# The experts' stage as one block: norm, gate and choosing interleaved with the shared expert's units

### What is the reference?

```python
    x = x + _L1_xattn_ref(ctx_2048, ctx_2048, _layernorm(x, axis=-1), L1_xattn_ssm_kernel, L1_xattn_D, 8)
    x = x + _L1_ffn_ref(_layernorm(x, axis=-1), L1_ffn_gate_w, L1_ffn_w_gate, ...)

    def _L1_ffn_ref(hidden_states, gate_w, w_gate, w_up, w_down, sw_gate, sw_up, sw_down):
        H, E, K, I, IS = 256, 16, 4, 176, 176 * 2
        x = hidden_states.reshape(-1, H)
        scores = jax.nn.softmax(jnp.einsum('th,eh->te', x, gate_w), axis=-1)
        topk_w, topk_idx = jax.lax.top_k(scores, K)
        topk_w = topk_w / jnp.sum(topk_w, axis=-1, keepdims=True)
        combine = jnp.zeros((T, E)).at[jnp.arange(T)[:, None], topk_idx].add(topk_w)
        a = jax.nn.silu(jnp.einsum('th,ehi->tei', x, w_gate)) * jnp.einsum('th,ehi->tei', x, w_up)
        y = jnp.einsum('tei,eih->th', a * combine[:, :, None], w_down)
        return y + jax.nn.silu(x @ sw_gate) * (x @ sw_up) @ sw_down
```

### What was edited?

The three blocks become one. The shared expert's three tiles are now the first of the weights; their 12 units (3 tiles, 4 groups) need no combine weights, so that they have no spreading matmul and only one product on VectorE, and they are written into TensorE's order between the transposes of the norm (now in eight halves of two sequences), the gate's products and the choosing. The first block of weights is loaded and split tile by tile. All engines' instructions up to unit 20 are put in one fixed order each. On TensorE the blocks 1 to 4 are unrolled, where a loop had two passes over two blocks. In the lists of calls `turn_back` transposes the previous output, `turn_normed` the normalised rows, `root` takes the square roots, `add`, `aggregate` and `invert` are the norm on VectorE, `set_head` and `set_rest` split one piece of the weights, `soften` is the silu, `head` and `rest` split the hidden tile.

```diff
-def stage_experts(nc, gate_w, up_gate, up_value, down, rows_of, XH, XL, YT, ident, before):
+def stage_experts(nc, gate_w, up_gate, up_value, down, rows_of, X, XH, XL, YT, ident, eps):
...
-    TILES, BLOCKS = 5, 5
+    TILES, BLOCKS, SHARED = 5, 5, 3
     UNITS = NG * TILES
+    ALONE = NG * SHARED
     BH = TILES * P
     UP, VALUE, DOWN, WIDTH = 0, CH * BH, 2 * CH * BH, 2 * CH * BH + TILES * D
-    PIECES = 16
-    PW = WIDTH // PIECES
+    ORDER = [(kind, t) for part in (range(SHARED), range(SHARED, TILES)) for kind in ("up", "down") for t in part]
+    PIECES = len(ORDER)
...
+        def load_first(sp):
+            for t in range(TILES):
+                for at, source in ((UP, up_gate), (VALUE, up_value)):
+                    sp.dma_start(raw[:, at:at + CH * BH].rearrange("p (c f) -> p c f", c=CH)[:, :, t * P:(t + 1) * P],
+                                 source.rearrange("(c p) f -> p c f", p=P)[:, :, t * P:(t + 1) * P]
+                                 ).then_inc(first_in[t], 16)
+                sp.dma_start(raw[:, DOWN + t * D:DOWN + (t + 1) * D],
+                             down[t * P:(t + 1) * P, :]).then_inc(first_in[t], 16)
...
-        before((ahead_sync,))
-
-        with ExitStack() as part, nc.Block() as block:
...
+                def turn_normed(j):
+                    if j == 2:
+                        pe.wait_ge(xl_kept, 1)
+                    if j > 2:
+                        pe.wait_ge(xl_kept, j)
+                    for b in range(2):
+                        pe.wait_ge(normed, 2 * j + b + 1)
+                        for c in range(CH):
+                            at = (b * CH + c) * P
+                            last = nc.tensor.transpose(fore_bank[j][:, at:at + P],
+                                                       xn[:, j // 2 % 2, 2 * (j % 2) + b, c * P:(c + 1) * P], ident[:, :])
+                    last.then_inc(n_turned, 1)
...
+                def up(n, r, g, t, w):
+                    for bank, at, made in ((gate_bank, UP, gate_made), (value_bank, VALUE, value_made)):
+                        if made is gate_made:
+                            wait(pe, silu_made, n - 1)
+                        else:
+                            value_read(pe, n - 2)
+                        for c in range(CH):
+                            cols = slice(at + c * BH + t * P, at + c * BH + (t + 1) * P)
+                            last = product(bank[r][:, :], WH[:, w, cols], WL[:, w, cols],
+                                           XH[:, c, GB * g:GB * g + GB, :], XL[:, c, GB * g:GB * g + GB, :],
+                                           c == 0, c == CH - 1)
+                        last.then_inc(made, 1)
...
+                def up_alone(n):
+                    g, t = n // SHARED, n % SHARED
+                    if g == 0:
+                        pe.wait_ge(rest_set, ORDER.index(("up", t)) + 1)
+                    if n == 0:
+                        pe.wait_ge(gate_kept, 2)
+                        pe.wait_ge(added, 2)
+                    if n == 1:
+                        pe.wait_ge(added, 3)
+                    pe.wait_ge(xl_kept, 2 * (g + 1))
+                    up(n, n % 2, g, t, 0)
+                def project_alone(n):
+                    g, t = n // SHARED, n % SHARED
+                    if g == 0:
+                        pe.wait_ge(rest_set, ORDER.index(("down", t)) + 1)
+                    project(n, n % 2, g, 0, t, t == 0, t == SHARED - 1)
...
+                for j in range(4):
+                    turn_back(j)
+                turn_normed(0)
+                turn_normed(1)
+                turn_back(4)
+                up_alone(0)
+                turn_normed(2)
+                turn_back(5)
+                up_alone(1)
+                turn_normed(3)
+                turn_back(6)
+                up_alone(2)
+                turn_normed(4)
+                turn_back(7)
+                project_alone(0)
+                turn_normed(5)
+                up_alone(3)
+                turn_normed(6)
+                project_alone(1)
+                turn_normed(7)
+                up_alone(4)
+                gate(0)
+                gate(1)
+                project_alone(2)
+                up_alone(5)
+                gate(2)
+                gate(3)
+                project_alone(3)
+                up_alone(6)
+                turn_logits()
+                project_alone(4)
+                for n in range(7, ALONE):
+                    up_alone(n)
+                    project_alone(n - 2)
+                pe.wait_ge(blanked, 2)
+                pe.wait_ge(rest_set, PIECES)
+                pe.wait_ge(rows_set, 1)
+                for n in range(ALONE, UNITS):
+                    r, g, t = n % 2, (n - ALONE) // 2, SHARED + n % 2
+                    up(n, r, g, t, 0)
+                    if n == ALONE:
+                        turn_chosen()
+                    pe.wait_ge(parts_made, 1 if n == ALONE else NG)
+                    spread(n, r, g, t, 0)
+                    if alone(n - 2):
+                        project_alone(n - 2)
+                    else:
+                        project(n - 2, r, NG + (n - 2 - ALONE) // 2, 0, t, t == SHARED, t == TILES - 1)
...
+                for b in range(1, BLOCKS):
+                    body(b, b % 2)
...
+                act.wait_ge(gate_turned, 1)
+                nc.scalar.activation(gh[:, :, :], gate_bank[0][:, 0:CH * EXPERTS].rearrange("p (c e) -> p c e", c=CH),
+                                     ACT.Copy).then_inc(gate_kept, 1)
+                root(0)
+                set_head(act, 0, 0, 0)
+                keep_xh(0)
+                set_head(act, 0, 0, 1)
+                root(1)
+                keep_xh(1)
+                set_head(act, 0, 0, 2)
+                soften(0, 0)
+                keep_xh(2)
+                root(2)
+                set_head(act, 0, 0, 3)
+                soften(1, 1)
+                head(0, 0)
+                keep_xh(3)
+                set_head(act, 0, 0, 4)
+                soften(2, 0)
+                keep_xh(4)
+                head(1, 1)
+                root(3)
+                set_head(act, 0, 0, 5)
+                keep_xh(5)
+                soften(3, 1)
+                keep_xh(6)
+                head(2, 0)
+                keep_xh(7)
+                soften(4, 0)
+                head(3, 1)
+                set_head(act, 0, 0, 6)
+                keep_logits(0)
+                keep_logits(1)
+                keep_alone(0)
+                set_head(act, 0, 0, 7)
+                soften(5, 1)
+                keep_logits(2)
+                keep_logits(3)
+                head(4, 0)
+                set_head(act, 0, 0, 8)
+                soften(6, 0)
+                head(5, 1)
+                set_head(act, 0, 0, 9)
+                act.wait_ge(shifted, 1)
+                nc.scalar.activation(score, score, ACT.Exp).then_inc(exped, 1)
+                soften(7, 1)
+                keep_alone(1)
+                head(6, 0)
...
+                normalise(0)
+                set_rest(pool, 0, 0, 0)
+                normalise(1)
+                set_rest(pool, 0, 0, 1)
+                set_rest(pool, 0, 0, 2)
+                set_rest(pool, 0, 0, 3)
+                normalise(2)
+                rest(0, 0)
+                set_rest(pool, 0, 0, 4)
+                rest(1, 1)
+                normalise(3)
+                set_rest(pool, 0, 0, 5)
+                rest(2, 0)
+                rest(3, 1)
+                set_rest(pool, 0, 0, 6)
+                set_rest(pool, 0, 0, 7)
+                rest(4, 0)
+                set_rest(pool, 0, 0, 8)
+                rest(5, 1)
+                set_rest(pool, 0, 0, 9)
+                for n in range(6, 10):
+                    rest(n, n % 2)
+                set_rest(pool, 1, 1, 0)
+                for n in range(10, UNITS - 1):
+                    rest(n, n % 2)
+                    set_rest(pool, 1, 1, n - 9)
...
+                def hide_alone(n):
+                    r = n % 2
+                    dve.wait_ge(silu_made, n + 1)
+                    dve.wait_ge(value_made, n + 1)
+                    wait(dve, hl_made, n - 1)
+                    nc.vector.tensor_tensor(hidden[:, r, :], silu[:, r, :], value_bank[r][:, :],
+                                            ALU.mult).then_inc(hidden_made, 1)
...
+                add(0)
+                add(1)
+                aggregate(0)
+                step(nc.vector.memset(padded[:, :, EXPERTS:], UNUSED))
+                step(nc.vector.memset(chosen[:, :, :, EXPERTS:ROWS], 0.0))
+                invert(0)
+                add(2)
+                add(3)
+                aggregate(1)
+                rest_of_x(0)
+                invert(1)
+                rest_of_x(1)
+                add(4)
+                rest_of_x(2)
+                add(5)
+                aggregate(2)
+                hide_alone(0)
+                invert(2)
+                rest_of_x(3)
```

(145 more changed lines are left out.)

368 lines of the change are left out of this document (202 added, 166 removed).

### What did one profiled run look like?

How to read it: one execution, slowest core, us unless ns; L and a number is a source line. 1 busy time by engine, 2 the same in 40 slices (tenths; PEclk the granted TensorE clock), 3 DMA queues, 4 the chain that set the end, 5 groups by cost and what they waited for, 6 DMA issues and landing times. The chain is left out here.

```text
span 1677.7 us, 21057 instructions
## 1 busy us (share of the span) xinstructions
PE 1348.8 (80%) x6627; PEld 1034.2 (62%) x6628; DVE 974.3 (58%) x1447; ACT 729.8 (44%) x1592; POOL 740.8 (44%) x702
## 2 busy tenths in 40 slices
PE   3899999999999403404878999783589999999997
PEld 3788888988988302103423333462368888888886
DVE  5344444444444496787689999789453333333333
ACT  3344444444444334787666666361333333323321
POOL 2232332332321262262379888688344343434332
PEclk8999999999999756757989999996689999999999
DMA  6310120120000002000010000000110101010001
GB/s 187 90 51 11 41 51 11 40 50 0 0 0 0 1 0 91 0 0 0 14 51 0 1 0 1 1 1 1 52 51 1 52 1 52 1 51 0 0 0 50
DMA packets 36294, 42.14 MB, mean 25 GB/s; under 512 B 4880, under 2 KB 32448, under 8 KB 35968
## 3 DMA queue, kind: packets, MB, share of 16 engines
q1 hardware_dynamic: 36224, 41.30, 8.6%
HBM read 39.19 MB, written 2.10 MB: 25 GB/s over the span
## 5 line engine op out<-in xcount | busy, mean ns | idle before, releaser
L2155 POOL TENSOR_TENSOR moe_hidden_rest<-moe_hidden,moe_hidden_head 128x512 fp32r<-128x512 f32 x100 | 129.0, 1290 | 266.3 <-ACT moe_hidden_head L2126 266.3
L375 POOL TENSOR_TENSOR attn_probs<-attn_probs,attn_inverse_sums 128x512 f32<-128x512 f32 x64 | 66.6, 1040 | 352.1 <-DVE attn_inverse_sums L529 352.1
L2194 DVE TENSOR_TENSOR moe_scaled<-moe_silu,moe_value_bank 128x512 f32<-128x512 f32 x100 | 68.8, 688 | 260.9 <-PE moe_value_bank L2081 260.9
L2133 ACT ACTIVATE moe_silu<-moe_gate_bank 128x512 f32<-128x512 f32 x100 | 59.8, 598 | 297.6 <-PE moe_gate_bank L2081 297.6
L1554 POOL TENSOR_TENSOR s_u<-s_dx,s_b_rows 128x1024 f32<-128x1024 f32 x64 | 149.6, 2356 | 6.2 <-ACT s_b_rows L1511 6.2
L1594 DVE TENSOR_TENSOR_SCAN s_h<-s_decay,s_u 128x1024 f32<-128x1024 f32 x64 | 146.1, 2283 | 3.9 <-POOL s_u L1554 3.8
L1465 PE MATMUL s_y_bank<-s_hc,all_ident 128*128 128x512 f32 x256 | 127.9, 623 | 0.5 <-DVE s_hc L1603 0.5
L573 ACT ACTIVATE attn_probs<-attn_s_bank,attn_neg_max 128x128 f32<-128x128 f32 x256 | 90.4, 365 | 66.9 <-DVE attn_neg_max L522 66.9
L546 ACT ACTIVATE attn_probs_turned<-attn_t_bank 128x512 f32<-128x512 f32 x64 | 38.2, 597 | 165.8 <-PE attn_t_bank L413 165.8
L515 DVE TENSOR_SCALAR attn_keys<-attn_k_bank,attn_bk 128x512 f32<-128x512 f32 x64 | 48.1, 751 | 72.2 <-PE attn_k_bank L394 72.2
L522 DVE TENSOR_REDUCE attn_neg_max<-attn_s_bank 128x4 f32<-128x512 f32 x64 | 44.3, 692 | 65.8 <-PE attn_s_bank L459 64.1
(11 more groups left out here) (322 smaller groups left out, 3894.1 us busy)
## 6 DMA issues: line engine op xcount, KB each, us to landing
moe_raw<-in_moe_gate SPq DMA_DIRECT2D x5, 640.0 KB, 4.1
moe_raw<-in_moe_value SPq DMA_DIRECT2D x5, 640.0 KB, 5.2
moe_raw<-in_moe_down SPq DMA_DIRECT2D x5, 640.0 KB, 7.4
all_x<-in_x SPq DMA_DIRECT2D x4, 512.0 KB, 5.6
all_y<-in_ctx SPq DMA_DIRECT2D x1, 2048.0 KB, 13.3
attn_codes<-in_L_attn_wq_codes SPq DMA_DIRECT2D x8, 256.0 KB, 2.6
attn_scales<-in_L_attn_wq_scales SPq DMA_DIRECT2D x32, 64.0 KB, 3.3
attn_codes<-in_L_attn_wk_codes SPq DMA_DIRECT2D x8, 256.0 KB, 3.8
```

The costliest lines, as they stand in the source:

```text
L375: nc.gpsimd.tensor_tensor(PR[:, j, :, :], PR[:, j, :, :], RS[:, j, :].unsqueeze(2).to_broadcast([P, GB, T]), ALU.mult).then_inc(probs_made, 1)
L2155: nc.gpsimd.tensor_tensor(HL[:, r, :], hidden[:, r, :], HH[:, r, :].bitcast(F32), ALU.subtract).then_inc(hl_made, 1)
L2194: nc.vector.tensor_tensor(scaled[:, r, :], silu[:, r, :], value_bank[r][:, :], ALU.mult).then_inc(scaled_made, 1)
```

### What were the times without the change?

| what | before |
|---|---|
| time, median of 3 runs (lowest to highest) | 1677.77 us (1677.14 to 1681.47) |
| the profiled execution: time, span | 1679.52 us, 1677.7 us |
| PE / DVE / ACT / POOL busy over the span | 80% / 58% / 44% / 44% |
| norm, gate and choosing, first to last | 1173.8 to 1226.7 us |
| the 100 units, first matmul to last projection | 1227.3 to about 1666 us |

### Faster or slower?

Run time went down by 1.2%.

The changed kernel takes 1658.14 us, the median of four runs (1655.18 to 1659.70), against 1677.81 us of the kernel before (1677.14 to 1681.47): a ratio of 0.9876, with a 95% interval of 0.9856 to 0.9896, so 19.7 us less. Part of that is not the change's.

The account below looks back on a forecast made before the run. TensorE bounds the units, nothing the 56 us ahead. From 1187, 436 us of units and about 14 left over end at 1637, not 1666; 29 us less about 4 became 26: 1652 us, 8 in 10 between 1643 and 1663.

Parts of the forecast that it names:

- the interleaving: Units of the TensorE-bound second stretch fill holes of the 56 us ahead, where TensorE is busy 27.10 us; 26 us less expected.
- The first unit: Start of the shared units in the merged stage: forecast at 1187 us, where the sum of TensorE's work begins.
- What is left of norm, gate and choosing: TensorE's work left after the first unit starts: 17.6 us at full clock, some 4 done by then, so about 14.
- The end: End of the units: 1637 instead of 1666, 29 us earlier; about 4 us set against it, 26 us less expected.
- The danger: First 12 units: helpers' steps queue in fixed orders, a unit takes twice 4.4 us, adding 53 us, about 1702; slower 0.04.
- The total of TensorE's work hardly alters. A unit takes 438/100 = 4.4 us.: TensorE's units: total work nearly unchanged at 4.4 us each; 12 shared units lose one matmul in 19, 2.7 us in all.
- may give back 1 or 2 us: TensorE's loop over blocks: unrolling it may give back 1 or 2 us.

### Why was the prediction right in its sum and wrong in one term?

**The main cause of the gain is the interleaving, as predicted.** The prediction was that units of the second stretch, in which TensorE is the limit, would fill holes of the 56 us before it, in which TensorE was busy only 27.10 us at a mean clock of 0.65. It is now busy 51.19 us of them at 0.86. With everything of the change kept except the interleaving, the kernel took 1678.96 us, as long as the kernel before (ratio 1.000 [0.999, 1.001]); with it, 1658.14 us: 20.8 us less, and 20.4 us less in the traces, if one counts from the end of the sublayers ahead, whose code is the same, to the end of the execution (504.4 and 484.0 us; 505.1 in the kernel before). Merging three blocks into one, the other order of the weights and the unrolled loop thus gained nothing in sum, in a run that also has the longer step of a unit told of below. With the old step put back the changed kernel takes 476.5 us of that kind, 28.6 less than the kernel before, which leaves an estimate of 8 us for the merging beside the 20.4; no run shows the merging at the old step by itself.

**The first unit** was put at 1187 us; it began at 1182.68, as its first operands were there. Of these 4.3 us, 3.2 are the earlier end of the sublayers ahead in that execution; counted from there the forecast was 14.4 us and the measured start 13.3, so the term was right within about 1 us.

**What is left of norm, gate and choosing** was put at 14 us of TensorE, with 4 us for half clock and unfilled holes, less 2.7 us for the 12 spreading matmuls that go: 15.3 us. From the first silu of a unit to the silu of unit 20 the kernel after takes 14.4 us longer than the one before. The holes left are 3.4 us over 74 us, and the first 5.3 us of units ran at a granted clock of 0.54. With the 1.0 us that the first unit loses from its first matmul to its silu it is 15.4, of which about 1 is the longer step. So that term was right.

**The end** was forecast some 26 us earlier. In the two traces the units end 25.0 us earlier, but that is in part luck: 3.2 of it lie ahead of the stage. Counted from there the units end 21.8 us earlier and the span 21.1, and the medians differ by 19.7. So the change gave about 5 us less than forecast; the pace of the units, below, cost 7.5 us in the traces.

**The danger, that fixed orders make a unit of the first twelve take twice its time, did not come.** From silu to silu the first twelve take 62.2 us, 5.2 us each, with the norm's and the gate's matmuls in them, and no wait of TensorE in the mixed stretch is longer than 1.4 us once units run.

**The step that failed: "The total of TensorE's work hardly alters. A unit takes 438/100 = 4.4 us."** The number of matmuls hardly altered, but their pace did. (The 4.4 us is a window over the count of units, with the filling, the emptying and the wait for the next stage in it; it is nearly the same on both sides of the sum and did no harm.) A unit took 4.307 us before and 4.387 us after, with the same 19 matmuls and TensorE at full clock. The cause lies in a side effect of the change that the prediction did not look at: merging the blocks puts the norm's and the gate's tiles in the same SBUF space as the units' working tiles, and so moves `hidden_head` and `hidden_rest`, which the projection's matmuls read, to other starts (a remainder of 480 bytes instead of 416 when divided by 512). With nothing altered but 448 unused bytes ahead of these two tiles, which puts them back to 416, the changed kernel took 1651.75 us (ratio 0.9838 [0.9822, 0.9854], a step of 4.307 us): 6.4 us of expected gain had gone there (7.5 us in the traces). The unchanged kernel, with 64 unused bytes ahead of the same tiles, lost as much: 1685.79 us against 1679.33. Without this loss the prediction of 1652 us would have met the time; with it the time is 6 us above it, within the range.

**Unrolling TensorE's loop "may give back 1 or 2 us": wrong cause.** About 2 us did come back at the ends of blocks, where a unit of the kernel before takes 0.7 us more. But with the loop alone unrolled the kernel took 1677.93 us, and these units still took 4.9 instead of 4.31 us. In the merged kernel with all units behind the choosing the 0.7 us are gone as in the changed kernel, so it is not the interleaving either. The trace of before shows GpSimd's last of 16 pieces of weights ending at 1573.37, just ahead of the next block's first matmul at 1573.56; the change has 10 pieces. That the fewer pieces gave it back is argued from this and not shown. The Trainium skill, page "Runtime: NRT & Kernel Launch", section "Instruction fetch mechanics", gives taken branches as a reason to prefer unrolled code; the run with the loop alone unrolled shows no gain from it here beyond 0.1 us at the end of a block.

### What carries over to other kernels?

Where one stage waits in a chain and the next is bound by TensorE, look for units of the second that need little of the first, and lay them into the chain in the engines' fixed orders: the gain is read ahead of time from the idle time of the first stretch. Here the mixing was worth 20.8 us, and the merging by itself nothing that could be measured, with the longer step in it. When a change moves allocations, compare the pace of the untouched inner loop in both traces (step to step, or matmuls in 100 us) and not its busy share, which is 100% at either pace. If it moved, shift the operands' tiles by a few unused bytes before looking for any other reason. And compare two traces from a point up to which the code is the same: here the sublayers ahead alone differed by 3.2 us from one execution to the other.

### What did the runs show of the hardware that was not expected?

The pace of matmuls in a row hung here on where two of the tiles that they read as moving operands begin in SBUF. The starts are worked out from the order in which the kernel allocates. With all moving operands of a unit at one remainder of 512 bytes (416), a matmul of 512 columns starts 226 to 227 ns after the one before it on average; with `hidden_head` and `hidden_rest` 64 bytes further (480) the mean over the unit is 4.387/19 = 231 ns, and with 128 bytes further (32) it is 4.353/19 = 229 ns. At a remainder of 480 it is the same in two regions of SBUF, and so at 416. At 480 the matmuls behind the projection that read unmoved tiles are slower too (232 ns in the gate, 230 in the value), until the pace settles at 227 ns ahead of the next projection. Whether it is the place itself or the difference between operands that follow each other, and whether 256 bytes would do as a period, was not tried and stays open. So does what makes it: ScalarE and GpSimd write these two tiles while TensorE reads them, and no run separates the reading from the writing.

The first matmuls of the changed stage follow each other at half that pace. TensorE's timeline of the kernel after:

```profile
1183.24 0.63 PE L2009 MATMUL moe_gate_bank<-moe_xh,moe_weight_rest 128*128 128x512 f32 x1
1183.67 0.63 PE L2010 MATMUL moe_gate_bank<-moe_xl,moe_weight_head 128*128 128x512 f32 x1
1184.09 0.63 PE L2008 MATMUL moe_gate_bank<-moe_xh,moe_weight_head 128*128 128x512 f32 x1
```

They start 0.42 to 0.43 us apart, where the granted clock is 0.54 of full speed over 5.3 us, near the lower level of 1.2 GHz; before them TensorE had turned tiles with idle times between. The Trainium skill, page "TensorE: Matmul & The Clock Gate", section "Back-to-back issue gap", gives N/1.2 ns as the gap of a single matmul of N columns at the lower clock, an estimate of 427 ns for 512; the trace agrees with 0.43 us. For the full clock the page's formula for a single matmul, N/2.4 + 2.5, makes an estimate of 216 ns, and for a stream of weight loads and matmuls it states about 131 ns; the mean of a unit never goes below 226 here, and the measurement decides.
